# Attention with contextual positions: the subtraction of low parts goes from VectorE to GpSimd

**Profiler page.** How to read it: one execution, slowest core, us unless ns; L and a number is a source line. 1 busy time by engine, 2 the same in 40 slices (tenths; PEclk the granted TensorE clock), 3 DMA queues, 4 the chain that set the end, 5 groups by cost and what they waited for, 6 DMA issues and landing times. The chain is left out here.

```text
span 3161.5 us, 47416 instructions
## 1 busy us (share of the span) xinstructions
PE 2900.5 (92%) x11698; PEld 1738.2 (55%) x11698; DVE 2745.8 (87%) x5564; ACT 2166.6 (69%) x4246; POOL 684.0 (22%) x1160
## 2 busy tenths in 40 slices
PE   4599999999999999999999999999999998499998
PEld 4355555555555555555555555555555554255554
DVE  5499999999999999999999999999999999166666
ACT  2377777877777777777777777777777777233332
POOL 0022222222222222222212222222222222133332
PEclk8699999999999999999999999999999999799999
DMA  3322222222222222222222222222222220245442
GB/s 127 98 61 52 53 52 52 53 66 53 53 53 53 53 53 53 66 54 53 53 53 53 53 53 66 52 48 52 51 52 53 53 47 7 55 106 107 105 109 61
DMA packets 183268, 193.22 MB, mean 61 GB/s; under 512 B 20696, under 2 KB 123232, under 8 KB 181984
## 3 DMA queue, kind: packets, MB, share of 16 engines
q1 hardware_dynamic: 181472, 186.12, 24.9%
q0 software_dynamic: 1536, 4.20, 0.3%
HBM read 63.89 MB, written 25.69 MB: 28 GB/s over the span
## 5 line engine op out<-in xcount | busy, mean ns | idle before, releaser
L373 PE MATMUL n_pO<-n_pr,n_va 128*65 128x512 f32 x2048 | 1056.8, 598 | 28.4 <-ACT n_oraw L457 18.3
L451 ACT ACTIVATE n_pr<-n_pT 128x512 f32<-128x512 f32 x1024 | 614.0, 600 | 321.1 <-PE n_pT L359 256.1
L336 PE MATMUL n_pS<-n_ks,n_qs 128*128 128x512 f32 x2048 | 602.0, 416 | 96.0 <-DVE n_fmax L497 59.7
L466 POOL TENSOR_TENSOR n_wX<-n_T,n_C 128x184 f32<-128x184 f32 x512 | 280.9, 549 | 1845.3 <-DVE n_T L504 1411.7
L355 PE MATMUL n_pT<-n_qs,n_ks 128*128 128x512 f32 x1024 | 514.3, 583 | 0.0
L336 PEld LDWEIGHTS n_pS<-n_ks,n_qs 128*128 128x128 f32 x2048 | 359.5, 191 | 192.9 <-issue 137.4
L364 PEld LDWEIGHTS n_pT<-ident,n_zs 128*128 128x128 f32 x2048 | 249.3, 141 | 352.8 <-issue 352.1
L521 DVE COPY_PREDICATED n_X<-n_low_bits,n_X 128x720 f32<-128x720 uint8 (+2 forms) x384 | 416.5, 1085 | 18.8 <-issue 1.0
L373 PEld LDWEIGHTS n_pO<-n_pr,n_va 128*65 128x65 f32 x2048 | 265.0, 137 | 220.5 <-issue 93.0
L521 DVE COPY_PREDICATED n_X<-n_high_bits,n_X 128x608 f32<-128x608 uint8 (+2 forms) x384 | 369.9, 963 | 14.4 <-ACT n_X L411 12.7
L494 DVE TENSOR_REDUCE n_fmax<-n_pS 128x1 f32<-128x512 f32 x512 | 346.6, 677 | 12.1 <-PE n_pS L336 12.0
(11 more groups left out here) (133 smaller groups left out, 3754.1 us busy)
## 6 DMA issues: line engine op xcount, KB each, us to landing
n_ks<-n_hi SPq DMA_DIRECT2D x256, 128.0 KB, 2.4
n_ks<-n_lo SPq DMA_DIRECT2D x256, 128.0 KB, 2.4
n_qs<-n_hi SPq DMA_DIRECT2D x128, 128.0 KB, 2.3
n_qs<-n_lo SPq DMA_DIRECT2D x128, 128.0 KB, 2.4
attnT_scratch<-n_oraw SPq DMA_DIRECT2D x128, 128.0 KB
aT<-attnT_scratch SPq DMA_DIRECT2D x32, 512.0 KB, 4.6
rc<-recip_scratch SPq DMA_DIRECT2D x64, 256.0 KB, 9.1
n_wd<-in_L_attn_Wkv_dram SPq DMA_DIRECT2D x64, 128.0 KB, 2.4
```

The costliest lines, as they stand in the source:

```text
L336: last = pe.matmul(m.pS[(s * NB + t) % 2][:, half * 512:half * 512 + 512], m.qs[pp][h][:, part * IW + t * 128:part * IW + (t + 1) * 128], ...
L373: pe.matmul(m.pO[0:DH + 1, 0:IW], m.va[pp][:, c, h, :], m.pr[c % RING][:, 0:IW], start=(c == 0), stop=(c == CHUNKS - 1)).then_inc(pv_done, 1)
L451: act.activation(m.pr[c % RING][:, 0:IW], m.pT[c % 2][:, 0:IW], ACT.Exp).then_inc(exp_done, 1)
L466: gp.tensor_tensor(wX[:, t, 0:W], T[:, t, :], C[:, t, 0:W], ALU.subtract).then_inc(w_made, 1)
```

**Starting point.**

| what | value |
|---|---|
| time, median of 3 runs | 3154.23 us (3152.92 to 3157.54) |
| the profiled execution | 3163.17 us, span 3161.5 us |
| busy: PE, DVE, ACT, POOL | 2900.5, 2745.8, 2166.6, 684.0 us |
| busy from 300 to 2300 us: PE, DVE, ACT, POOL | 1908.79, 1897.05, 1564.83, 419.03 us |
| PE's scores waited for the DMA of n_ks<-n_lo, 300 to 2300 us | 13.8 us, 13 times |
| PE's scores waited for DVE's maxima, 300 to 2300 us | 29.7 us, 49 times |
| ACT's n_U waited for DVE's running sum, 300 to 2300 us | 45.9 us, 98 times |

**Computes.**

```python
q, k, v = h @ Wq, *split(h @ Wkv)               # 16 heads of 64
sim = einsum('bid,bjd->bij', q, k) * scale
G = sigmoid(sim)
P = minimum(reversed_cumsum(G), 63)
E = einsum('bnc,ct->bnt', q, pos_emb)
w = P - floor(P)
sim = sim + w * E[ceil(P)] + (1 - w) * E[floor(P)]
out = softmax(sim) @ v                          # then Wout, gate, layer norm, experts
```

**Change tried.** The subtraction moves from VectorE's program to GpSimd's. The first one of a slot stands at the head of GpSimd's slot, ahead of the fractions; a second one stands behind the fractions of the second tile. The four subtractions of the first pair move likewise.

```diff
+    def pool_low(gp, n, i):
+
+        half = USES[i][1]
+        gp.wait_ge(proj_set, PJ * n + i + 1)
+        gp.tensor_tensor(m.lo[half][:, :], m.raw[half][:, :], m.hi[half][:, :].bitcast(FP32), ALU.subtract).then_inc(lo_set, 1)
...
-    def dve_low(dve, n, i):
-
-        half = USES[i][1]
-        dve.wait_ge(proj_set, PJ * n + i + 1)
-        dve.tensor_tensor(m.lo[half][:, :], m.raw[half][:, :], m.hi[half][:, :].bitcast(FP32), ALU.subtract).then_inc(lo_set, 1)
...
     @blk.gpsimd
     def _(gp):
 
+        for i in LOWS:
+            pool_low(gp, 0, i)
+
         def slot(it, s, g):
-            mid = unit(it, s, g, 1)
-            if mid:
-                for t in range(NB):
+            mid, pj = unit(it, s, g, 1), project_at(it, s)
+
+            def low(k):
+                if pj and k < len(pj[2]) and USES[pj[2][k]][0] in "qk":
+                    pool_low(gp, pj[0], pj[2][k])
+            low(0)
+            for t in range(NB):
+                if mid:
                     pool_fractions(gp, mid[0], t)
+                if t == 1:
+                    low(1)
...
     @blk.vector
     def _(dve):
-        for i in LOWS:
-            dve_low(dve, 0, i)
...
             top(0)
             top(1)
-            low(0)
             if mid:
                 dve_bits(dve, mid[0])
-            low(1)
             move(5)
```

More of the change, by code:

```diff
@@ L721, in _ @@
     def _(dve):
-        for i in LOWS:
-            dve_low(dve, 0, i)
         def slot(it, s, g):
[L726 to L730, removed]
+            front, mid = unit(it, s, g, 0), unit(it, s, g, 1)
             def top(t, *halves):
```

**Predicted.** VectorE was taken to set the pace in three slots of four. Of 94.6 us of subtractions removed, 38 us were to come back, plus 26 us from shorter key waits: together 64 us, giving 3090 us, between 3045 and 3138.

**Outcome.** Change in run time: +0.38%.

The kernel takes 3169.94 us (median of five runs, 3169.06 to 3171.23) where it took 3157.54 us (five runs, 3152.92 to 3161.07): the ratio is 1.0038, with a 95% interval of 1.0027 to 1.0049. It became slower by about 12 us, 0.4%, clear of the spread of the runs. The profiled execution has a span of 3167.4 us, 5.9 us more than that of before.

What follows compares the result with a forecast made beforehand.

Steps and rivals of the forecast that it cites:

- VectorE sets the pace: Middle stage: VectorE nearly full, busy 18.92 of 19.69 us for example, and limiting three slots out of four.
- free there: GpSimd in the middle stage works only 4.2 us of a slot of about 20, leaving room for 1.5 us subtractions.
- second term: Fourth slot of a pair: scores wait less for the keys' low parts, 0.8 us a pair, 26 us.
- a free move: Subtractions on GpSimd without delaying products: 38 us from relieving VectorE plus 26 us from shorter key waits, together 64 us.
- The wait of the scores for the keys' transfer: Fourth slot: scores waited 1.82 us for the keys' low parts; GpSimd sends the first half some 6 us earlier.
- the products would not be delayed: GpSimd's subtractions fall into its idle time before the first fraction and the 3.30 us before the third, delaying no products.
- The forecast's own way to slower: GpSimd's 1.5 us passes stretch VectorE's simultaneous work by their length: about 97 us, 3251 us; chance of slower 0.07.

**Why the prediction was wrong: GpSimd was idle, the way to its data was not.**

The forecast was 3090 us (3045 to 3138); 3169.94 us were measured.

- **That VectorE sets the pace was right.** Over the kernels run here VectorE's busy time spreads over 201 us and the span follows it, while the difference of the two moves by 35 us, the other way:

| kernel | VectorE busy, us | span, us | difference, us |
|---|---|---|---|
| GpSimd writes zeros, reads nothing | 2672.3 | 3108.5 | 436.2 |
| before | 2745.8 | 3161.5 | 415.7 |
| only the second key half on GpSimd | 2750.3 | 3164.4 | 414.1 |
| the change | 2756.1 | 3167.4 | 411.3 |
| the head's subtraction after the add-and-max | 2787.8 | 3193.2 | 405.4 |
| the head's subtractions twice | 2873.3 | 3274.3 | 401.0 |

- **The step that failed is that GpSimd "is free there".** It was idle, and that was read as room for the work; the forecast's sum took 94.6 us of subtractions off VectorE and put what they do to VectorE's other instructions at nothing. But GpSimd's read and VectorE's read of a second SBUF operand exclude each other. The subtraction at the head of GpSimd's slot met the end of VectorE's: it stood still under the scan of the bias, went ahead in the gap behind it, and the first add-and-max of the logits waited until it ended, 1.10 us instead of 0.35 us. All add-and-max instructions together went from 149.2 to 220.7 us. The subtraction between the tiles met the first predicated copy in 29 of 128 slots (median 1.17 us there, 0.84 us elsewhere; 10.3 us in all) and stretched the mask of the low bits in two. The mask of the high bits grew by 5.8 us by another way: with the subtraction gone from in front of it, it starts while a fraction on GpSimd still runs, and it grew as much when GpSimd wrote zeros. In sum, without the overlaps of neighbours, VectorE was rid of 84 us of subtractions and its other work grew by 94 us, so its busy time ended 10.3 us higher, from 2745.8 to 2756.1 us. That is the main cause of the 12 us.
- **Shown by taking the read away.** With GpSimd writing zeros into the same tiles at the same places, and reading nothing, the add-and-max was back at 348 ns, VectorE's busy time fell to 2672.3 us and the kernel took 3113.27 us, 0.9845 of before. With the three subtractions at the head done twice, it took 3281.19 us: idle GpSimd time that costs about 106 us to use. With the head's subtraction put off until after the add-and-max, that was back at 347 ns, the running sum behind it went from 915 to 1291 ns, and the time was 3194.68 us. So the loss does not belong to one instruction; it goes to whichever two-operand instruction the subtraction meets. Not tested is a GpSimd instruction that reads one operand only, nor one that reads and is as short as a write of zeros (0.53 us, twice in a row).
- **The Trainium skill states the rule.** The Trainium skill's page "SBUF — State Buffer", section "Who interferes with whom", says that a VectorE instruction with two SBUF inputs contends with a GpSimd instruction that reads SBUF, not with one that only writes it, that the shared pair of ports is an exclusive lock, and that the order of issue decides who blocks. The traces agree: 1.10 us against 0.35 us beside a reading GpSimd, 0.35 us beside a writing one, and a subtraction of 1.26 us at its shortest that took up to 2.74 us when it came under the scan.
- **The size of the gain was not far off, though its second term was too large.** Forecast were 64 us from a free move; the run without GpSimd's reads, which leaves out the low parts' values, gained 50 us. The wait of the scores for the keys' transfer did vanish with the change, as forecast, but it was 13.8 us in 2000 us, about 25 pairs, where the forecast's 0.8 us a pair makes 20 us. How the 50 us divide between the two terms no run shows. That the products would not be delayed was right: VectorE's idle time before the first of them is 4.4 us before and after. But VectorE was held up at the end of its slot, ahead of the running sum and the maxima that free TensorE's score banks: TensorE's wait for these maxima went from 29.7 to 54.3 us and ScalarE's wait for the running sum from 45.9 to 90.2 us in the same stretch.
- **The forecast's own way to slower was this one**, GpSimd's passes stretching VectorE's work, with 97 us as its price and 0.07 as the chance of any slowdown. The mechanism was right, the chance was too low, and the price too high: a pass that comes under a scan does not stretch the scan, and it cost the add-and-max behind it some 0.75 us, not 1.5.
- **Why slightly worse and not even.** The subtraction had cost VectorE about 0.67 us from its start to the next instruction's (1057.22 to 1057.89 us in the trace of before), less than its own 0.74 us, because neighbours overlap at their ends; what came in its place was waiting of 0.7 to 0.8 us. This is an account by rows and not an experiment of its own. With only the second half of the keys on GpSimd the kernel took 1.0018 of before (1.0008 to 1.0028): VectorE was rid of 21.4 us of subtractions (20 us without the overlaps), and the first copy and the mask of the low bits grew by 18.8 us.

**What to carry to other kernels.**

In this kernel, idle time on GpSimd was only usable for an instruction that reads SBUF where VectorE, in that same moment, did not need a second operand from SBUF. This kernel's fractions take 0.50 to 0.59 us beside maxima that read PSUM, and the maxima stay at 0.68 and 0.48 us, as without a fraction beside them; the subtractions met scans, the add-and-max, copies and masks, and gave back all they had saved. Before moving a two-operand instruction from a full VectorE to GpSimd, read which VectorE instructions run in the window where it lands, and count the length of the pass as VectorE's wherever these have two SBUF operands. The masks show that one with a single SBUF operand can be held up too.

**What the runs showed that was not expected.**

- A scan of 1.70 us was not stretched by a subtraction that began under it (1.70 us again), but the subtraction got nowhere until the scan ended: the order of issue decides who waits. The other order is in the trace after the change too, where the subtraction began 0.07 us before the scan:

```profile
164.58 1.29 POOL L476 TENSOR_TENSOR n_lo<-n_raw,n_hi 128x512 fp32r<-128x512 f32 x1 [3.80 <-ACT n_hi L423]
164.65 2.78 DVE L550 TENSOR_TENSOR_SCAN n_C<-n_wX,n_vX 128x740 f32<-128x740 f32 x1
```

- A mask with one SBUF operand (tensor_scalar on int32) was held up as well: 1.63 us instead of 0.53 us when a subtraction had begun 0.04 us before it. The Trainium skill's "SBUF — State Buffer", in the same section, lists tensor_scalar among the operations that can enter a two-port mode, where the operands allow it, and then contend; the row agrees.
- Writes of GpSimd cost nothing over a scan or over the add-and-max: 0.53 us for 128x512 zeros, and neither is stretched. In one slot the writes ran into a mask of the low bits: the mask took 0.94 us instead of 0.53, and the second write 0.71 us.
